# Where a megakernel's gathers stand in GpSimd's queue: two gathers of a token tile pulled apart, five gather pairs behind waits of their own

## What was changed

Only POOL's program changes, in three places.

In the expert stage the waits of `gather_h` are set anew. Pair 1 had none and now waits for the 63rd `hi_ready` (the tanh of step 62, counted from 0). Pair 2 waited for `pre_ready` 61 (the projections of the last tile, whose memory it overwrites) and now waits for the 16th `gate_mm`, the last gate product of the first recurrence. Pair 3 had none and now waits for `xt_mm` 2. Pairs 4 and 5 waited for `xt_mm` 1 and 2 and now wait for 3 and 4, as all later ones do for j-1.

In the second recurrence the four gathers of tiles 3 and 4 wait for 1, 3, 5 and 7 finished steps. In tiles k = 1 and 2 a wait for `h2_ready` 6 or 10 stands ahead of the second gather. From tile 3 on the first gather of a tile stands ahead of the quantise in POOL's order and the second one behind it.

```diff
             def gather_h(j, par, tokens=NTOK):
+                if j == 1:
+                    pool.wait_ge(hi_ready, STEPS - 1)
                 if j == 2:
-                    pool.wait_ge(pre_ready, STEPS - SPT + 1)
-                if j >= 4:
-                    pool.wait_ge(xt_mm, (j - 3, j - 1)[j >= 6])
+                    pool.wait_ge(gate_mm, TILES)
+                if j >= 3:
+                    pool.wait_ge(xt_mm, j - 1)
                     pool.sem_inc(waited, 1)
...
             def tanh_tile(k, par):
+                if k >= 1 and live(k + 4):
+                    gather_y(k + 4, par, 0)
                 if live(k - 3, TILES - 1):
                     quantise_hidden(k - 3, 1 - par)
                 if k >= 1 and live(k + 4):
-                    gather_y(k + 4, par, 0)
+                    if k < 3:
+                        pool.wait_ge(h2_ready, SPT * k + 2)
                     gather_y(k + 4, par, 1)
...
             for t in (3, 4):
-                gather_y(t, t % 2, 0)
-                gather_y(t, t % 2, 1)
+                for c in range(2):
+                    pool.wait_ge(h2_ready, 4 * t + 2 * c - 11)
+                    gather_y(t, t % 2, c)
```

## What the kernel has to compute

```python
def step(h, z_t):                                   # layer 0, 64 steps
    gate = sigmoid(h @ Wh.T + z_t @ Wz.T + b)
    return tanh(h * leak + gate * z_t)
# layer 0 feed-forward, 8 experts, the 2 best of each token
gate_hidden = einsum('nh,erh->ner', x, W_A)         # scores: its norm per expert
g  = einsum('ner,efr->nef', gate_hidden, W_B)
up = einsum('nh,efh->nef', x, W_up)
y  = einsum('nef,ehf->neh', silu(g) * up, W_down)   # mixed by a softmax of the 2 scores
h_next = tanh(xw_t + h_prev @ Wh)                   # layer 1, 64 steps
out = bitlinear(gelu(bitlinear(h, w1)), w2)         # inputs and weights quantised
```

## Baseline

| | us |
|---|---|
| median of 3 runs (lowest to highest) | 412.53 (411.54 to 413.56) |
| profiled execution, its own time | 410.87 |
| its span, first to last instruction | 409.1 |
| busy: PE, DVE, ACT, POOL | 330.8, 265.3, 231.7, 223.2 |

### Its profile

One profiled execution on the slowest core, in us unless ns is written; L12 is line 12 of the kernel. 1 busy time (PEld: TensorE's weight loads), 2 busy tenths in 40 slices (PEclk: granted clock), 3 DMA queues, 4 the chain that ended last, 5 costly groups with the idle time before them and its releaser, 6 DMA issues.

```text
span 409.1 us, 11966 instructions
## 1 busy us (share of the span) xinstructions
PE 330.8 (81%) x3816; PEld 228.1 (56%) x3817; DVE 265.3 (65%) x910; ACT 231.7 (57%) x730; POOL 223.2 (55%) x219
## 2 busy tenths in 40 slices
PE   1587777766845999899999898999948887888984
PEld 1444444444522667567666565666735666666852
DVE  5545565578844887685866686535436866768884
ACT  2356666655635555455554464455535766767982
POOL 5559999998964353545455455542034545444220
PEclk9999999999986999999999999999988989999999
DMA  8991267541231467522222222242221112121001
GB/s 209 211 385 63 78 245 267 178 160 40 77 91 38 152 178 210 165 88 73 74 74 84 72 87 71 71 77 52 67 66 45 47 55 67 56 72 51 29 27 52
DMA packets 24922, 42.97 MB, mean 105 GB/s; under 512 B 4066, under 2 KB 17762, under 8 KB 23988
## 3 DMA queue, kind: packets, MB, share of 16 engines
q1 hardware_dynamic: 19120, 23.50, 18.3%
q0 software_dynamic: 5488, 18.98, 15.8%
q10 hardware_dynamic: 276, 0.01, 0.0%
HBM read 28.97 MB, written 13.50 MB: 104 GB/s over the span
## 4 chain that ended last, share of the span: by engine, by line
PE 46%; DVE 8%; another core or an unknown queue 8%; ACT 8%; issue 3%; DMA 0%; ACTq 0%; DVEq 0%; SPq 0%
PE bank L1043 12%; PE bank L1019 10%; PE bank L1031 4%; PE bank L1006 3%; PE bank L837 2%; PE bank L1150 2%; PE bank L844 2%; PE bank L1180 2%; ACT z_hi L753 2%; PE bank L997 1%; PE bank L1134 1%; ACT wrec L765 1%; PE bank L999 1%; DVE peak L1739 1%
## 5 line engine op out<-in xcount | busy, mean ns | idle before, releaser
L837 PE MATMUL bank<-h_hi,wrec_hi 128*128 128x32 f16 x512 | 43.7, 180 | 43.2 <-ACT h_hi L639 27.0
L837 PEld LDWEIGHTS bank<-h_hi,wrec_hi 128*128 128x128 f16 x512 | 33.6, 97 | 71.9 <-ACT h_hi L639 47.8
L539 POOL DMA_INDIRECT xs<-hs_rows,row_of_slot x37 | 35.2, 952 | 70.0 <-PE bank L999 58.0
L1043 PE MATMUL bank<-wdn_s,wrec 128*128 x468 | 60.0, 275 | 4.7 <-ACT wrec L681 3.4
L1019 PE MATMUL bank<-wup_s,xt 128*128 x234 | 62.9, 379 | 0.0
L1579 DVE TENSOR_TENSOR wrec<-bank,wrec 128x512 f16<-128x512 f32 x39 | 26.9, 690 | 47.0 <-ACT wrec L681 40.5
L1043 PEld LDWEIGHTS bank<-wdn_s,wrec 128*128 128x128 f16 x468 | 43.3, 97 | 24.4 <-issue 12.2
L563 POOL DMA_INDIRECT z_lo<-y_rows,slot_i x32 | 32.2, 1007 | 38.8 <-DVE stage L1693 25.0
L1309 DVE TENSOR_TENSOR_SCAN bank<-bank,terms 128x128 f32<-128x128 f32 x64 | 27.6, 432 | 27.9 <-ACT bank L635 25.7
L542 POOL DMA_INDIRECT gs<-gate_rows,row_of_slot x39 | 37.8, 968 | 11.9 <-issue 11.9
L837 PE MATMUL bank<-h_hi,wrec_lo 128*128 128x32 f16 x512 | 42.1, 177 | 0.0
(11 more groups left out here) (261 smaller groups left out, 964.9 us busy)
## 6 DMA issues: line engine op xcount, KB each, us to landing
y_rows<-z_lo SPq DMA_DIRECT2D x39, 128.0 KB
stage<-wup POOLq DMA_DIRECT2D x2, 2048.0 KB, 10.9
gate_rows<-ga_s SPq DMA_DIRECT2D x16, 256.0 KB, 2.7
stage<-wdn POOLq DMA_DIRECT2D x2, 2048.0 KB, 10.5
stage<-wb SPq DMA_DIRECT2D x2, 1024.0 KB, 13.6
hs_rows<-hs_out SPq DMA_DIRECT2D x16, 128.0 KB, 2.6
stage<-w SPq DMA_DIRECT2D x4, 512.0 KB
stage<-x_tm SPq DMA_DIRECT2D x4, 512.0 KB
```

The costliest lines, as they stand in the source:

```text
L539: pool.indirect_dma_start(out=xs[par][:, :], out_offset=None, in_=hs_dram[0:tokens, :], in_offset=bass.IndirectOffsetOnAxis(ap=row_of_slot ...
L837: mm(fm(par)[:, ft, cols], w[:, m, kt, fcols], h_hi[pp][:, kt, pcols], start=False, stop=True, skip_group_check=True)
L1043: ins = mm(bank[6][:, 0:D], act_t[:, a, ft, :], w_slice(wdn_s, b, ft, e), start=n == 0, stop=n == len(todo) - 1)
```

## Timing with the edit

The kernel now needs 1.1% less time.

The changed kernel takes 407.47 us (median of 6, 405.06 to 410.41) against 412.08 us before (411.40 to 413.56): a ratio of 0.9886, 95% interval 0.9853 to 0.9919, so 4.7 us less by the ratio (4.6 by the medians). The forecast was 408.4 us. A second series on another occasion gave 407.02 against 412.54: 0.9838 (0.9791 to 0.9885).

What follows compares the result with a forecast made beforehand. It took the serial recurrences to be held by PE signals coming late under POOL's back-to-back gathers. Terms -8.1 + 5.4 - 1.4 + 6.4 - 6.4 = -4.1 us gave 408.4 us, range for 8 in 10 402 to 414.

Steps and rivals of the forecast that it cites:

- C: First four gathers of the second recurrence: only three run in a row, so the hold ends one gather earlier, -1.4 us.
- B: Expert stage, waits of pairs 2 to 5: pairs meet as four gathers in a row and hold PE's signals, +5.4 us.
- D: Second recurrence, tiles 3 to 5: quantise queued behind a waiting gather, less holds that go, plus lower clock, +6.4 us.
- A: End of first recurrence, pairs 1 to 3: sigmoids of steps 62 and 63 earlier, gate matmuls at upper clock, -8.1 us.
- E: Second recurrence, tiles 6 to 11: gathers apart, six ACT waits go (-8.8), single gathers hold 0.4 a tile, -6.4 us.
- Late landing: Rival: later-issued expert-stage pairs are not there when PE comes; 412.7 us, no change; chance 0.17.
- slow rival: Second recurrence: quantise late in tiles 6 to 11 too, no saving there, full loss in tiles 3 to 5; 418.5 us; chance 0.10.
- fast one: Rival: a short hold costs nothing, so B = 0 and E = -8.8; 400.6 us; chance 0.11.

Runs made afterwards that it cites:

- e1: The kernel before with only the new waits of the expert stage: 404.33 us, 0.989 of before.
- e5: e3 with pairs 2 and 3 of the expert stage following pair 1 without a wait, six gathers in a row: 401.82 us, 0.9847 of before.
- e10: e9 with spacer copies also in expert pairs 1 to 3 and ahead of the four early gathers of y: 400.61 us, 0.9754 of before.
- e9: e7 with the spacer between the two gathers of every expert-stage pair from 4 on: 394.10 us, 0.9531 of before.
- e2: The kernel before with only the edits of the second recurrence: 411.16 us, 1.0025 of before.
- e3: The changed kernel with the quantise ahead of both gathers again in tiles 3 to 5 of the second recurrence: 397.87 us, 0.9726 of before.
- e8: e7 with pairs 1 to 5 waiting as in the kernel before and a spacer behind each of the first eight gathers: 402.39 us, 0.9747 of before.
- e7: The changed kernel with, in second-recurrence tiles 3 to 11, quantise ahead of both gathers and three scratch copies between them: 395.83 us, 0.965 of before; again 397.51, 0.9657.

## Looking back

### Why the prediction came out right, step by step

The sum was -4.1 us and 408.4; measured are -4.7 us and 407.47. It was right in its mechanism, and partly right by luck: C has the right number for a wrong reason, and in the table's stretches, where the clock's 1.1 us belong to B (forecast +4.3 there), the errors of B (-0.7) and D (+0.8) cancel.

- **A** was sized at -8.1: 7.0 us for the two sigmoids and 1.1 us for a higher clock at the gate matmuls. The column A ends at the sigmoid of step 63 and reads -6.9 (-6.8 to -6.9 in eleven profiles), so the 7.0 us came as worked out. The gate matmuls lie in the stretch of B. Their 1.1 us did not come in the changed kernel, where the first four take 1.89 us as before; it did in e1, e5 and e10, where they take 1.04 us behind the same idle time of 0.46 us. That PE is idle for less is no promise of the upper level a moment later: this part of the term hung on chance.
- **B** was sized at +5.4 and is +1.4 to +3.6, the upper end with a lower clock. The place failed: the four gathers of pairs 2 and 3 hold almost nothing in the changed kernel (DVE's wait for PE's first up product, in the middle of them, is 1.83 us, and was 1.85 before), and pairs 4 and 5 don't meet. In e1 they do meet, four in a row from 128.00, and B is +1.4. In the changed kernel's trace the loss starts at pair 4: ACT's copy at 132.45 waits 1.55 us by "remote", DVE gets to its routing work later, PE idles 1.83 us at 136.22, and then runs twelve matmuls in 2.67 us at the lower clock in place of 1.58 before. That pair 4's hold is the cause is read from this trace and not shown: e9 spaces that pair, and B is +1.6 all the same, with PE waiting 1.57 us there for `gs` to land. Six in a row cost 4.5 us at this place (e5), so a hold of meeting gathers is real, but not certain.
- **C** was -1.4 and reads -1.5, and the step is wrong all the same: e1 shows the same without the split. I took the 3.79 us of one profiled execution for the price of four gathers in a row; e1, with the same four, waits 2.32 us.
- **D** was +6.4 and is +7.2 (+5.9 in e2): the quantise behind a waiting gather. The waits of PE, 3.60, 2.97 and 2.47, are what was worked out (3.8, 3.0, 2.3). e3 shows that all of the loss goes with the order of the queue. The two smaller terms in it, 3.7 us for holds that go and 1 us for the clock, were not measured by themselves; the runs with the spacer put the holds nearer to 1 us.
- **E** was -6.4 and is -6.2 (-5.1 to -7.3 in the other profiles with gathers apart). The 0.4 us a tile that I left for single gathers fit this sum, but their reason is not shown: in e8 a single gather holds nothing, and a part of the 8.8 us could not go in any case, since a tanh without a hold still waits for PE (0.82 us at 346.26). e7 shows that the first gather's place against the quantise is no part of E.
- **The rivals.** Late landing is not in the changed kernel: PE waits for a gather once, 0.8 us, in place of the 1.4 us of the earlier trace rows. It is what the next step runs into, though (e8, e10). The rule of the Trainium skill that I set beside it ("DMA: Bandwidth & Descriptors", Rules for kernel authors: issue a transfer early, wait for it late) is borne out by e10, where PE waits 11.8 us for rows issued late; e5 shows its price here, 5 us for rows issued early but all at once. The slow rival did not come: a gather of these tiles still waits for the combine (1.43 us at 347.28), but PE's wait for the quantise is 0.3 us at most. The fast one is out by its own terms, with B at +1.4 to +3.6 and not 0 and E at -6.2 and not -8.8. In part it was right: four gathers at 123.64 hold next to nothing, and most of the waits by "remote" in the expert stage cost little (e9).

The change thus spends in the second recurrence what it gains there. With the quantise left in its place in tiles 3 to 5 it would have been worth 2.7%, and with distance by a spacer 3.5% (e7) or, in the expert stage too, 4.7% (e9).

### What to carry to other kernels

When an instruction is pulled apart from its twin by putting other work between them, ask what that work now waits behind: in an in-order queue the first of them must be ready first, or a pure spacer is the better divider. Where a wait has no engine to blame, lay the timeline of every engine that issues indirect gathers beside it. And compare the same instruction of two traces, stretch by stretch, before a difference of totals is believed: here two stretches that the change doesn't touch hid all but 0.5 us of a gain of 4.7.

### What the runs showed of the hardware that was not expected

- Gathers of 0.95 us with 0.30 us between them can hold PE's signals; with 1.4 us between them (a spacer of 1.1 us) the recurrence gains 5.8 to 7.3 us over six tiles, for idle copies alone. Whether it is the distance or the number under way at once is open.
- The length of a hold isn't fixed: four gathers held the tanh of the second recurrence until 5.76 us behind their start in one profile and 4.25 in another (e1); four at 123.64 held nearly nothing; six held DVE for 8.63 us. What decides is open.
- The granted clock fell to its lower level (1.2 GHz) for matmuls that came 1.83 us after the last, and was at this level for the gate matmuls behind an idle time of 0.46 us at the end of the recurrence. In e1 the same matmuls behind 1.82 and 0.46 us ran at the upper level (1.59 us for twelve, 1.04 for four), so the idle time just ahead doesn't decide alone.
